# A hybrid block's state-space front in another order: z projected behind x, a decay operand spread on VectorE, and a diagonal operand laid out with heads in pairs

## The chip, the cores and the metric

The kernel runs on all 8 cores of one Trainium2 chip. Each core takes one half (256 tokens) of one of four sequences of 512 tokens, and core pairs share nothing while they run: a core of a second half computes the first half's state for itself. The time is the device time of the slowest core, in microseconds; the median of the runs is what is compared.

## The reference, cut to what matters

The block is a Mamba layer, a mixture-of-experts layer (FFN), a chunked state-space layer (SSD), and the FFN again. The change lies in the SSD layer's front and in how its main part reads one operand:

```python
proj = x @ W_in                       # x: layer-normed rows; W_in: 256 x 1312
z, x_raw, B_mat, C_mat, dt_raw, lambda_raw, theta_raw = split(proj)   # 512, 512, 64, 64, 64, 64, 32
x_raw = silu(x_raw); B_mat, C_mat = rms_norm(...) * bias
dt = clip(softplus(dt_raw + dt_bias), 1e-4, 0.5)
cum = -cumsum(mean(dt) * theta_raw)   # angles; cos and sin of them
B_mat, C_mat = rotate(B_mat, cos, sin), rotate(C_mat, cos, sin)
lam = sigmoid(lambda_raw); alpha = exp(A * dt)
# x_gamma = x*lam; x_beta = shifted x * (1-lam)*alpha; B_shift = shifted B
y = ssd(x_gamma, A, B, C, dt) + ssd(x_beta, A, B_shift, C, dt)        # 64 heads of 8, chunks of 32
y = rms_norm(y) * silu(z)
out = y @ W_out
```

Inside `ssd`, per head and chunk of 32 tokens: `Y_diag[l,p] = sum_s (C_l . B_s) * exp(sum of dA from s to l) * x[s,p]`, and a state (8 x 64 per head) is carried from chunk to chunk.

## The kernel before, in words

Tokens stand in 4 tiles of 128 rows; the last two (m = 0, 1) are the core's own, the first two are only a prefix whose end state is wanted. Five engines run five instruction lists that are written out by hand and meet at semaphores; nothing reorders them, apart from weight loads. PSUM is handed out by a table of numbered uses: use n takes bank n mod 6 and, through the list `was_read`, waits until the sixth use before it has been read.

The front, in TensorE's order (L2078 to L2110): the small columns of `W_in` for each tile (`project_rest`), x (`project_x`), the cumulated angles (`sum_angles`), the shift by one token (`next_token`), sums of the decays (`following_decay`, `running_decay`), z (`project_z`), the decay exponents of the first group of heads (`decays(0, 0)`), the head decays spread over rows (`spread_decay`), B and C turned (`turn_bc`), the prefix state (`prefix_state`), C times B (`c_dot_b`). Then `sequence(m)` goes over four steps j of 16 heads: `decays` fills one of two PSUM banks, ScalarE takes its exponential into `e`, VectorE masks it (`mask`), and `earlier_tokens(m, j)` (L1995) multiplies it with `xbd`, a block-diagonal copy of the weighed x. Between them stand the chunk states, the turned states (`turn_prev`), the part of earlier chunks and, one tile late, `tail(m)` (the output projection and the sum of squares).

`xbd` (128 rows; 2 tiles x 4 chunks x 512) holds, in row block i (32 rows) and chunk c, the 32 tokens of chunk c for the heads with index i modulo 4, and zeros elsewhere, so that one product with a weight of 128 rows x 32 columns (4 heads x 8) serves four heads. VectorE writes the weighed x to `xgw[m]` (`weigh_inside`, L2375), which lies in the buffers of `y` and `y2`, and SyncE's queue copies it block by block: 16 DMAs of 16 KB per tile (L1836). The second tile's DMAs wait for all of the first tile's. `earlier_tokens(m, 0)` waits for the tile's 16, the first `combine` (which overwrites `y`) for the first 16, and ScalarE's first `square` (which overwrites `y2`) for all 32. As a weight, `xbd` is read at a step of HG = 16 elements.

The decay operand `mst` (128 x 2048 per tile, `dA` broadcast along 32 columns, times a mask) is made by GpSimd (`decay_operand`, L1790), for both tiles. The other actors of the front are `rates` (L2326 to L2335), `angles` (L2351 to L2355), `norm_bc` (L2340, L2343), `rotate` (L2384 to L2391, with `weigh`, L2366 and L2367, in its middle) on VectorE, and on ScalarE `trig` (L2183 to L2185), `chunk_decay` (L2189), `take_head_decay` (L2199), `take_z` (L2194) and `take_decay` (L2203), with table loads by hand between them (L83).

## Time and profile before

| | |
|---|---|
| time, 3 runs | 249.85 us median (249.27 to 250.04) |
| the profiled execution | 252.14 us; its slowest core's span 249.5 us, the others 245.6 to 249.0 |
| TensorE busy | 203.8 us, 82% of the span |
| VectorE busy | 181.8 us, 73% |
| ScalarE busy | 118.2 us, 47% |
| GpSimd busy | 94.6 us, 38% |
| DMA queues | 12.30 MB, 49 GB/s on average |
| the SSD layer on this core | from about 156 to 222 us of the span |

All trace times are of core 3, in us from the start of its span. The 2.6 us between the span and the execution's time lie outside of what the engines record. The chain of waits is the path that ended last, followed back through whoever released each step. Busy times of TensorE overlap since matmuls are pipelined; how far one piece of the chain lies from the next says how fast a series of them runs. A matmul of f32 operands shows as two records, so 128 matmuls of `earlier_tokens` are 256.

### The profile page before, as it was taken

How to read it: one execution, taken by the hardware profiler on the slowest of the kernel's cores; microseconds unless marked ns; L12 is line 12 of the kernel's file. 1: busy time of each engine (PE TensorE's matmuls, PEld its weight loads, DVE VectorE, ACT ScalarE, POOL GpSimd, SP SyncE). 2: the span in 40 equal slices, each digit the busy share in tenths (PEclk: the TensorE clock that was granted, in tenths of full speed). 3: DMA queues.
4: the chain of work that ended last, by engine and by line, in shares of the span. 5: the costliest groups of instructions: out<-in, count | busy, mean ns of one | idle time of the engine just before them, and what ended most of it. 6: DMA issues, size and time to landing. Idle time of an engine off the chain costs nothing. (4 is left out here: it accounts for less than half of the span.)

```text
span 249.5 us, 3613 instructions; the slowest of 8 cores (245.6 to 249.5 us)
## 1 busy us (share of the span) xinstructions
PE 203.8 (82%) x1214; PEld 132.8 (53%) x1214; DVE 181.8 (73%) x430; ACT 118.2 (47%) x221; POOL 94.6 (38%) x137
## 2 busy tenths in 40 slices
PE   7469989864776778796899997794998999998981
PEld 6258676321211343432466554652787999974641
DVE  1256499999999989999769797649857648266542
ACT  7203699993676224441157432475671125033340
POOL 7033007755445426547964112217088300102011
PEclk9958999999557587999999999999599999999997
DMA  4869474420202020200000000000010100000000
GB/s 106 240 147 287 144 222 119 128 88 0 84 0 84 3 84 1 84 0 0 0 3 0 1 0 4 0 0 0 8 26 22 25 13 3 3 0 0 0 21 22
DMA packets 11420, 12.30 MB, mean 49 GB/s; under 512 B 3718, under 2 KB 9866, under 8 KB 11402
## 3 DMA queue, kind: packets, MB, share of 16 engines
q1 hardware_dynamic: 11402, 12.08, 16.2%
q8 instruction: 9, 0.15, 0.2%
q14 instruction: 9, 0.07, 0.1%
HBM read 11.25 MB, written 0.29 MB: 46 GB/s over the span
## 5 line engine op out<-in xcount | busy, mean ns | idle before, releaser
L911 POOL TENSOR_TENSOR shared_region<-shared_region,m_c_sb 128x512 f32<-128x512 f32 x32 | 40.5, 1266 | 20.1 <-DVE shared_region L1351 19.9
L1028 PE MATMUL m_yps<-shared_region,ident 128*128 128x512 f32 x64 | 40.9, 729 | 6.1 <-DVE m_y L1362 3.7
L1196 ACT ACTIVATE shared_region<-m_delta,m_a_neg 128x256 f32<-128x256 f32 x64 | 27.5, 496 | 14.0 <-DVE shared_region L1351 11.5
L1028 PEld LDWEIGHTS m_yps<-shared_region,ident 128*128 128x128 f32 x64 | 14.5, 231 | 11.4 <-issue 5.0
L656 DVE SCALAR_TENSOR_TENSOR f_acc<-f_s,f_gate,f_acc 128x256 f32<-128x256 f32 x30 | 14.7, 491 | 3.3 <-ACT f_s L532 2.1
L1018 PE MATMUL m_Bps<-m_bc,m_sel 96*128 96x512 bf16 x22 | 9.5, 438 | 8.9 <-DVE shared_region L1351 8.9
L1351 DVE TENSOR_TENSOR_SCAN shared_region<-shared_region,m_carry,m_Bps 128x256 f32<-128x256 f32 x22 | 15.9, 740 | 0.9
L907 POOL COPY m_carry<-shared_region 128x2 f32<-128x2 f32 x16 | 3.0, 185 | 31.7 <-DVE shared_region L1351 31.7
L1340 DVE TENSOR_TENSOR m_Bps<-m_u,m_Bps 128x512 f32<-128x512 f32 x22 | 14.9, 677 | 0.0
L1351 DVE TENSOR_TENSOR_SCAN shared_region<-shared_region,m_Bps 128x256 f32<-128x256 f32 x22 | 14.1, 674 | 0.8
L479 PE MATMUL m_front<-f_parts,f_zh 128*128 128x512 f16 x48 | 14.3, 379 | 0.4 <-ACT f_s L532 0.4
L1018 PEld LDWEIGHTS m_Bps<-m_bc,m_sel 96*128 96x128 bf16 x22 | 2.3, 104 | 21.8 <-DVE shared_region L1351 20.9
L532 ACT ACTIVATE f_s<-m_front,scale_back 128x512 f32<-128x512 f32 x12 | 8.1, 682 | 11.0 <-PE m_front L482 11.0
L978 PE MATMUL m_front<-m_xc,m_w_conv 128*128 128x256 f32 x32 | 10.3, 492 | 3.3 <-DMA m_conv_b<-in_L_attn_a_conv_b 3.3
L2443 DVE SCALAR_TENSOR_TENSOR s_st<-s_st,s_ecs,s_sps 128x64 f32<-128x64 f32 x32 | 6.5, 274 | 7.7 <-PE s_sps L2011 7.7
L83 ACT ACT_TABLE_LOAD x9 | 11.5, 1283 | 0.2
L1795 POOL TENSOR_TENSOR s_rr<-s_ms,shared_region 128x1 f32<-128x1 f32 x2 | 1.1, 546 | 27.6 <-DVE s_ms L2462 27.6
L978 PEld LDWEIGHTS m_front<-m_xc,m_w_conv 128*128 128x128 f32 x32 | 8.0, 255 | 5.3 <-issue 3.6
L1995 PE MATMUL s_yps<-s_e,shared_region 128*32 128x32 f32 x256 | 10.3, 225 | 0.0
L1995 PEld LDWEIGHTS s_yps<-s_e,shared_region 128*32 128x32 f32 x256 | 9.7, 151 | 0.6 <-issue 0.3
L2210 ACT ACTIVATE s_e<-s_dps 128x512 f32<-128x512 f32 x8 | 4.8, 595 | 9.8 <-PE s_dps L1973 9.8
L479 PE MATMUL m_front<-f_parts,f_zl 128*128 128x512 f16 x24 | 9.1, 379 | 0.0
(400 smaller groups left out, 512.6 us busy)
## 6 DMA issues: line engine op xcount, KB each, us to landing
m_c_sb<-m_c_rows SPq DMA_DIRECT2D x8, 512.0 KB, 3.8
split_whole<-in_L_ffn_expert_w SPq DMA_DIRECT2D x8, 256.0 KB, 8.0
s_w_in<-in_L_attn_b_W_in SPq DMA_DIRECT2D x2, 656.0 KB, 7.0
m_w_conv<-in_L_attn_a_conv_w SPq DMA_DIRECT2D x1, 1024.0 KB, 9.6
x_res<-in_L_attn_a_x SPq DMA_DIRECT2D x2, 256.0 KB, 7.2
m_w_in<-in_L_attn_a_in_proj_w SPq DMA_DIRECT2D x1, 512.0 KB, 6.7
s_w_out<-in_L_attn_b_W_out SPq DMA_DIRECT2D x1, 512.0 KB, 9.7
shared_region<-s_y SPq DMA_DIRECT2D x32, 16.0 KB, 1.8
```

The lines of the kernel that those rows point to most:

```text
L83: self.nc.scalar.activation(self.out[:, self.n:self.n + 1], self.one[:], func)
L479: nc.tensor.matmul(hps, z_part[:, q, k, :], self.weights.parts[:, j, w_part, k, :], start=(k == 0 and z_part is self.zh and w_part == 0), ...
L532: nc.scalar.activation(self.s[:, q, EB * j:EB * (j + 1), :].rearrange("p e n -> p (e n)"), self.h_bank(unit), ACT.Silu, scale=self.scale.b ...
L656: ins = nc.vector.scalar_tensor_tensor(acc, self.s[:, q, e, :], gate, acc, ALU.mult, ALU.add)
L911: nc.gpsimd.tensor_tensor(hc[:, step % NHC], hs[:, step % NHS], bc_mid(c_sb[:, quad % 2, n % NCQ, :], KD), ALU.mult).then_inc(s_hc, 1)
L978: mm = nc.tensor.matmul(bank_of(h, CV)[:, m * TH:(m + 1) * TH], w_conv[:, j, k, m * P:(m + 1) * P], xc[:, k, h * TH + j:h * TH + j + TH], ...
L1018: nc.tensor.matmul(bx[step % len(bx)], sel[:, n, :], bc_mid(bc3[:, h, :], KD), start=True, stop=True).then_inc(s_B, 1)
L1028: nc.tensor.matmul(yps[:].rearrange("p k t -> p (k t)"), ident[:], hc[:, step % NHC].rearrange("p k t -> p (k t)"), start=(n == 0), stop=( ...
L1196: ins = nc.scalar.activation(dA[:, step % NDA, m, :], delta[:, h, m, :], ACT.Exp, scale=a_neg[:, m, n:n + 1])
L1340: nc.vector.tensor_tensor(bank, u[:, h], bank, ALU.mult).then_inc(s_bx, 1)
L1351: ins = nc.vector.tensor_tensor_scan(hs[:, step % NHS, m, :], dA[:, step % NDA, m, :], bx[step % len(bx)][:, m, :], carry[:, n, m:m + 1] i ...
L1995: mm = nc.tensor.matmul(yps[i * Q:(i + 1) * Q, j, c * Q:(c + 1) * Q], xbd[:, m, c].rearrange("p i q g -> p (i q) g")[:, :, NG * j + i], e[ ...
```

## The change

Four things are done. (1) TensorE projects z right behind the angles' sums, before the shift and the decay sums; the bank table is renumbered to fit, `turn_bc` goes ahead of `spread_decay` and `decays(0, 0)`, and the prefix state goes behind `c_dot_b` and `decays(0, 1)`. ScalarE takes z ahead of the exponentials, and two table loads go. (2) VectorE makes tile 0's decay operand, behind the rotation; GpSimd makes the second one later, and `spread_b` first. (3) VectorE normalises and rotates B and C straight behind the angles; the weighing comes behind the rotation, and both `weigh_inside` come later. (4) `xbd` and `xgw` keep two heads side by side innermost: `weigh_inside` becomes two instructions, the DMA's rows of 512 bytes become 8 pieces of 64 bytes each, and the weight is read at a step of 2 elements. Cut to its core (the remaining waits follow the renumbered banks):

```diff
-        xbd = const.xbd.rearrange("p (m c i q g) -> p m c i q g", m=NM, c=NC, g=HG, i=NQ)
+        xbd = const.xbd.rearrange("p (m c g i q b) -> p m c g i q b", m=NM, c=NC, b=2, i=NQ, q=HP)
...
-        ZT, ZT_LAST, CUM, QS, WC, HC, EC, BCT, PS, CBT = 0, 4, 11, 12, 13, 14, 17, 19, 20, 21
-        RE, XP, ZP = (2, 3, 5, 6), (7, 8, 9, 10), (15, 16)
+        ZT, ZT_LAST, CUM, QS, WC, HC, BCT, EC, CBT, PS = 0, 4, 11, 14, 15, 16, 17, 18, 20, 21
+        RE, XP, ZP = (2, 3, 5, 6), (7, 8, 9, 10), (12, 13)
...
-            decay_operand(0)
+            spread_b()
             scale_prefix()
-            spread_b()
             prepare_outer(0)
-            decay_operand(1)
+            last_decay_operand()
             prepare_outer(1)
...
-                        sp.dma_start(xbd[i * Q:(i + 1) * Q, m, c, i], xgw[m][c * Q:(c + 1) * Q, i]
-                                     ).then_inc(s_inner, 16)
+                        sp.dma_start(xbd[i * Q:(i + 1) * Q, m, c, :, i].rearrange("p g q b -> p g (q b)"),
+                                     xgw[m][c * Q:(c + 1) * Q, i].rearrange("p g q b -> p g (q b)")).then_inc(s_inner, 16)
...
-                                              xbd[:, m, c].rearrange("p i q g -> p (i q) g")[:, :, NG * j + i],
+                                              xbd[:, m, c, pair].rearrange("p i q b -> p (i q) b")[:, :, one],
...
             sum_angles()
+            for i in range(NG // GB):
+                project_z(i)
             next_token()
+            pe.wait_ge(s_dA, 1)
             following_decay()
             running_decay()
-            for i in range(NG // GB):
-                project_z(i)
-            decays(0, 0)
+            turn_bc()
             for i in range(NG // GB):
                 spread_decay(i)
-            turn_bc()
+            decays(0, 0)
+            c_dot_b()
+            decays(0, 1)
             prefix_state()
-            decays(0, 1)
-            c_dot_b()
...
             trig()
+            for i in range(NG // GB):
+                take_z(i)
             primer.load(act, ACT.Exp)
             chunk_decay()
             take_head_decay()
-            primer.load(act, ACT.Silu)
-            for i in range(NG // GB):
-                take_z(i)
-            primer.load(act, ACT.Exp)
...
-                nc.vector.tensor_tensor(
-                    xgw[m].rearrange("p i q g -> p g i q"), xg[:, TB + m, :].rearrange("p (g i q) -> p g i q", i=NQ, q=HP),
-                    heads(gw[:, TB + m, :].rearrange("p (g i) -> p g i", i=NQ)), ALU.mult).then_inc(s_g, 1)
+                for b in range(2):
+                    ins = nc.vector.tensor_tensor(
+                        xgw[m].rearrange("p i g q b -> p b g i q")[:, b],
+                        xg[:, TB + m, :].rearrange("p (g b i q) -> p b g i q", b=2, i=NQ, q=HP)[:, b],
+                        heads(gw[:, TB + m, :].rearrange("p (g b i) -> p b g i", b=2, i=NQ)[:, b]), ALU.mult)
+                ins.then_inc(s_g, 1)
+
+            def first_decay_operand():
+                dve.wait_ge(s_dA, 1)
+                nc.vector.tensor_tensor(mst[:, 0], bc_last(dA[:, TB, :], Q), bc_mid(mask_rs[:], H), ALU.mult).then_inc(s_mst, 1)
...
-            seen_later()
-            weigh_inside(0)
             norm_bc()
             rotate()
+            seen_later()
+            weigh()
+            first_decay_operand()
+            take_bc()
+            weigh_inside(0)
+            own_weights()
             weigh_inside(1)
-            take_bc()
-            own_weights()
             take_prefix_state()
```

On VectorE, from the last step of the angles (L2355) on, the order before was (`s_gw` is the weight of each head, `s_y` the home of the weighed x, `s_zn` the rotation's products, `s_br` the rotated B and C):

```order
L2355 TENSOR_SCALAR s_arg<-s_arg 128x128
L2359 TENSOR_TENSOR s_gw<-s_pp,s_yps 128x256
L2375 TENSOR_TENSOR s_y<-s_xg,s_gw 128x16x32
L2340 TENSOR_TENSOR s_bsq<-s_rest,s_brr 128x512
L2343 TENSOR_TENSOR s_bsq<-s_bsq,s_row 128x512
```

The same place now, further along, where the first weighed x is written (`s_mst` is the decay operand):

```order
L2397 TENSOR_TENSOR s_br<-s_zn 128x8x32
L2359 TENSOR_TENSOR s_gw<-s_pp,s_fps 128x256
L2366 TENSOR_TENSOR s_ww<-s_ww,s_gw 128x128
L2367 SCALAR_TENSOR_TENSOR s_ww<-s_ww,keep_factor,s_gw 128x128
L2384 TENSOR_TENSOR s_mst<-s_dA,shared_region 128x2048
L2411 COPY s_bT<-s_ops 64x256
L2412 COPY shared_region<-s_ops 64x4x32
L2411 COPY s_bT<-s_ops 64x256
L2412 COPY shared_region<-s_ops 64x4x32
L2376 TENSOR_TENSOR s_y<-s_xg,s_gw 128x8x4x8 x2
```

The instruction that writes tile 0's weighed x, and with it the start of the 32 DMAs, has moved from second behind the angles to behind the normalising, the rotation, the weighing, the new operand and the four copies of `take_bc`.

On ScalarE, behind the sine and cosine, the order before was (`s_ww` and `s_hd` are decays, `s_szT` is silu of z, `s_ecs` the spread decays):

```order
L2185 ACTIVATE s_th<-s_kk,shared_region 128x128
L83 ACT_TABLE_LOAD
L83 ACTIVATE primer_out<-primer_one 128x1
L2189 ACTIVATE s_ww<-s_fps 128x256
L2199 ACTIVATE s_hd<-s_fps 64x256
L83 ACT_TABLE_LOAD
L83 ACTIVATE primer_out<-primer_one 128x1
L2194 ACTIVATE s_szT<-s_mps,scale_back 128x512
L2194 ACTIVATE s_szT<-s_sps,scale_back 128x512
L83 ACT_TABLE_LOAD
L83 ACTIVATE primer_out<-primer_one 128x1
L2203 ACTIVATE s_ecs<-s_ops 128x512
```

and is now:

```order
L2187 ACTIVATE s_th<-s_kk,shared_region 128x128
L2196 ACTIVATE s_szT<-s_yps,scale_back 128x512
L2196 ACTIVATE s_szT<-s_fps,scale_back 128x512
L83 ACT_TABLE_LOAD
L83 ACTIVATE primer_out<-primer_one 128x1
L2191 ACTIVATE s_ww<-s_mps 128x256
L2201 ACTIVATE s_hd<-s_sps 64x256
L2205 ACTIVATE s_ecs<-s_yps 128x512
```

Both takings of z stand ahead of one table load, and two loads with their small activations are gone.

## Rows read from the trace of the kernel before

**Rows 1.** The chain of waits, 170 to 222 us: start, length, engine, tile, line, records.

```profile
by line: PE s_yps L1995 19.1%; PE s_dps L1973 11.5%; DVE s_v L2335 7.3%; PE s_ops L2041 6.7%; PE s_sps L2011 5.4%; PE s_mps L1891 4.4%; DVE s_st L2443 3.9%; PE s_yps L1986 3.6%; PE s_fps L1944 3.3%; PE s_mps L2053 3.3%; PE s_sps L1891 2.5%;
...
171.16 3.82 DVE s_v L2335
175.03 1.22 PE s_yps L1907 x2
...
181.40 1.31 PE s_sps L1891 x12
...
188.57 0.69 PE s_mps L1934 x61
...
195.79 2.41 PE s_yps L1995 x64
...
209.39 1.73 PE s_mps L2053 x8
211.12 0.79 PE s_mps L2056 x8
...
215.91 2.39 PE s_yps L1995 x64
```

**Rows 2.** Instructions in order of time, VectorE and GpSimd: start, length, then the instruction.

```profile
170.71 0.42 DVE L2334 TENSOR_TENSOR s_pp<-s_dt,s_le 128x256 f32<-128x256 f32 x1
170.87 3.82 POOL L1790 TENSOR_TENSOR s_mst<-s_dA,shared_region 128x2048 f32<-128x2048 f32 x1 [1.57 <-DVE s_dA L2333]
...
189.54 3.71 POOL L1790 TENSOR_TENSOR s_mst<-s_dA,shared_region 128x2048 f32<-128x2048 f32 x1
...
192.54 1.26 DVE L2424 TENSOR_TENSOR s_e<-s_e,s_cbm 128x512 f32<-128x512 f32 x1
```

**Rows 3.** Busy time by stretch, with granted clock, DMA share and GB/s at the end.

```profile
92.00:95.00 3.00, 1.25 (x3) 0.40 (x3) 2.91 (x5) 0.91 (x2) 1.80 (x2) 1.00 0.01 3
...
177.00:179.00 2.00, 2.00 (x10) 1.59 (x9) 1.90 (x3) 1.97 (x4) 0.00 (x0) 0.50 0.00 0
...
178.50:189.00 10.50, 10.50 (x125) 8.74 (x126) 7.42 (x19) 7.28 (x14) 6.06 (x6) 0.89 0.10 24
```

**Rows 4.** Groups of TensorE's weight loads and of VectorE, by form: busy us, mean ns.

```profile
L1995 PEld LDWEIGHTS s_yps<-s_e,shared_region 128*32 128x32 f32 x256 | 9.7, 151 | 0.6 <-issue 0.3
L1934 PEld LDWEIGHTS s_mps<-shared_region,s_bT 128*32 128x32 f32 x64 | 0.7, 109 | 0.1
...
L2375 DVE TENSOR_TENSOR s_y<-s_xg,s_gw 128x512 f32<-128x512 f32 x2 | 2.0, 1024 | 0.1
L2343 DVE TENSOR_TENSOR s_bsq<-s_bsq,s_row 128x512 f32<-128x512 f32 x1 | 0.7, 692 | 0.0
```

**Rows 5.** SyncE's queue in order of time.

```profile
10.25 0.59 SPq L836 DMA_DIRECT2D m_a_log<-in_L_attn_a_A_log  x1
31.76 0.80 SPq L171 DMA_DIRECT2D f_w_r<-in_L_ffn_router_w  x1
178.51 0.61 SPq L1836 DMA_DIRECT2D shared_region<-s_y  x1
...
187.81 0.58 SPq L1836 DMA_DIRECT2D shared_region<-s_y  x1
189.71 1.73 SPq L1836 DMA_DIRECT2D shared_region<-s_y  x2
```

**Rows 6.** The instructions of line L1836: all 32, and their time to landing.

```profile
L1836 SPq DMA_DIRECT2D shared_region<-s_y x32: 508/575/1182, 178.5 to 200.1; - x32
...
DMA to landing us min/median/max: 1.8/1.8/2.5
```

**Rows 7.** ScalarE in order of time.

```profile
176.92 0.40 ACT L2185 ACTIVATE s_th<-s_kk,shared_region 128x128 f32<-128x128 f32 x1
177.34 1.28 ACT L83 ACT_TABLE_LOAD   x1
...
178.75 0.37 ACT L2189 ACTIVATE s_ww<-s_fps 128x256 f32<-128x256 f32 x1
```

More of the change, by code:

```diff
@@ L1657, in phase_ssd_ffn @@
         y2 = sb("y2", [P, NG, P])
-        xgw = [home[:].rearrange("p g t -> p (g t)").rearrange("p (i q g) -> p i q g", i=NQ, q=HP) for home in (y, y2)]
+        xgw = [home[:].rearrange("p g t -> p (g t)").rearrange("p (i g q b) -> p i g q b", i=NQ, q=HP, b=2) for home in (y, y2)]
         gT = bsq[:].rearrange("p a n -> p (a n)").rearrange("p (g t) -> p g t", g=NG)
@@ L1723, in phase_ssd_ffn @@
         s_x = sem("x_updated")
-        ZT, ZT_LAST, CUM, QS, WC, HC, EC, BCT, PS, CBT = 0, 4, 11, 12, 13, 14, 17, 19, 20, 21
-        RE, XP, ZP = (2, 3, 5, 6), (7, 8, 9, 10), (15, 16)
+        ZT, ZT_LAST, CUM, QS, WC, HC, BCT, EC, CBT, PS = 0, 4, 11, 14, 15, 16, 17, 18, 20, 21
+        RE, XP, ZP = (2, 3, 5, 6), (7, 8, 9, 10), (12, 13)
         was_read = [(s_zl, 1), (s_zl, 2), (s_rest, 1), (s_rest, 2), (s_zl, 3), (s_rest, 3), (s_rest, 4),
-                    (s_xg, 1), (s_xg, 2), (s_xg, 3), (s_xg, 4), (s_arg, 1), (s_g, 1), (s_dcs, 1), (s_hcs, 1),
-                    (s_sz, 1), (s_sz, 2), (s_ecs, 1), (s_ecs, 2), (s_bT, 4), (s_z0, 1), (s_cbm, 1)]
+                    (s_xg, 1), (s_xg, 2), (s_xg, 3), (s_xg, 4), (s_arg, 1), (s_sz, 1), (s_sz, 2), (s_g, 1), (s_dcs, 1),
+                    (s_hcs, 1), (s_bT, 4), (s_ecs, 1), (s_ecs, 2), (s_cbm, 1), (s_z0, 1)]
         front_banks = [yps[:].rearrange("p g t -> p (g t)"), fps[0][:], fps[1][:], mps[:],
@@ L1786, in spread_b, with last_decay_operand @@
                 ins.then_inc(s_bm, 1)
-            def decay_operand(m):
+            def last_decay_operand():
                 pool.wait_ge(s_dA, 1)
-                nc.gpsimd.tensor_tensor(mst[:, m], bc_last(dA[:, TB + m, :], Q), bc_mid(mask_rs[:], H),
+                pool.wait_ge(s_mst, NM - 1)
+                nc.gpsimd.tensor_tensor(mst[:, NM - 1], bc_last(dA[:, NT - 1, :], Q), bc_mid(mask_rs[:], H),
                                         ALU.mult).then_inc(s_mst, 1)
@@ L1993, in earlier_tokens @@
                 for i in range(NG):
+                    pair, one = divmod(NG * j + i, 2)
                     for c in range(NC):
                         mm = nc.tensor.matmul(yps[i * Q:(i + 1) * Q, j, c * Q:(c + 1) * Q],
-                                              xbd[:, m, c].rearrange("p i q g -> p (i q) g")[:, :, NG * j + i],
+                                              xbd[:, m, c, pair].rearrange("p i q b -> p (i q) b")[:, :, one],
                                               e[:, j, i, c * Q:(c + 1) * Q], start=False,
@@ L2005, in chunk_states @@
                         pe.wait_ge(s_bm, 1)
-                        pe.wait_ge(s_sz, NG // GB)
+                        pe.wait_ge(s_hcs, 1)
                 wait_if(pe, s_rs, 2 * NC * (2 * m + pair))
@@ L2019, in turn_prev @@
                     if m == 0:
-                        pe.wait_ge(s_bT, 4)
+                        pe.wait_ge(s_ecs, NG // GB)
                 else:
@@ L2025, in turn_prev @@
                     if m == 0:
-                        pe.wait_ge(s_ecs, 1)
+                        pe.wait_ge(s_bT, 4)
                 out = (fps[0], ops[:].rearrange("p g t -> p (g t)"))[pair]
@@ L2048, in tail @@
                 if m == 0:
-                    pe.wait_ge(s_cbm, 1)
+                    pe.wait_ge(s_z0, 1)
                 wait_if(pe, s_x, m)
@@ L2118, in _ @@
             ffn.router(pe, F0)
-            pe.wait_ge(s_z0, 1)
+            pe.wait_ge(s_cbm, 1)
             ffn.experts(pe, F0, 0)
@@ L2387, in rotate @@
                 nc.vector.tensor_tensor(rt[:, 3], x2, cosb, ALU.mult).then_inc(s_rt, 1)
-                weigh()
                 dve.wait_ge(s_rt, 1)
```

## The prediction

> **What bounds the kernel now.** The page comes first: TensorE is busy for 82% of the span, no engine is full. The chain of waits in the layer that changes [rows 1] then names the piece that ends last. It sits on VectorE for 3.82 us at 171.16 and hardly leaves TensorE from 175.03 on. What VectorE does there is a multiplication of 128x256, and its twin just ahead took 0.42 us; the instructions in order of time show why: GpSimd's decay operand ran from 170.87 for 3.82 us, and VectorE came free when it ended [rows 2]. A second case is the mask at 192.54, 1.26 us long, which ends 0.55 us behind GpSimd's second operand (189.54 + 3.71 = 193.25) [rows 2]. Both read two operands in SBUF. So on this core VectorE is held while a GpSimd instruction runs.
>
> TensorE pays twice: 3.8 us without work, and then a clock of 0.50 [rows 3], the lower of its two levels, 1.2 GHz, under which the decay sums and half of z run; the other half, at 181.40, takes 1.31 us at full clock [rows 1]. Behind that, `earlier_tokens` is the largest line: 19.1% of these 52 us, 9.9 us for 256 records, the 64 at 195.79 spaced 37.7 ns [rows 1].
>
> **The change part by part.** I lay the new order out in time, with durations from the rows.
>
> *The stall goes.* `qq` costs 0.42 us as its twin did, and ends at 171.6. Angles took 1.45 us before (174.90 to 176.35), so 173.05. Normalising is two instructions of 0.69 (174.5), and sine and cosine end at 174.05 (0.95 us in all), in time. Rotation is four products and two sums at a step of 0.34 us: 176.6, against 182.3 before. TensorE projects z at once behind the angles' sum, at full clock: 2 x 1.31 us [rows 1], ending at 173.9; the shift and decay sums end at 175.75.
>
> *ScalarE.* Two loads of 1.28 us go [rows 7], with 0.2 us each of small activations. The two takings of z (0.69 us) end at 175.45, the load at 176.75; `ww` is ready at 177.2, `hd` at 177.6, some 1.9 us earlier than before.
>
> *The operand on VectorE.* No row shows this one. Nearest: 0.42 us for 256 columns [rows 2] and 0.69 for 512 [rows 4], 1.05 ns a column more, so 2048 columns cost 2.3 us; the lower end is that, the upper GpSimd's own 3.8 [rows 2], if the engines meet. I take 2.3. It stands behind `weigh`, which waits 0.6 us for GpSimd's `spread_b`: 178.55 to 180.85. Behind it queue `take_bc` (1.55 us, to 182.4) and `weigh_inside(0)`.
>
> *`weigh_inside`.* One instruction of 1.02 us [rows 4] becomes two of 256 columns: between 0.42 each, the rate of plain operands, and 0.6 if the step still costs. I take 1.0 in all, and 0.7 us for meeting GpSimd's `scale_prefix`. It ends at 184.1. Before, it ended at 178.5.
>
> *The DMAs are now late.* This is what replaces the stall. The first DMA went out at 178.51, the sixteenth at 187.81: a step of 0.62 us on SyncE's queue [rows 5]. It landed 1.8 us later [rows 6], at 189.6, and the second tile's first one went out at 189.71 [rows 5]. TensorE only wanted them at 195.79 [rows 1], 6.2 us of slack. Now the first goes out at 184.15, 5.6 us later, so nearly all of this slack is used.
> Each DMA also falls into 256 pieces instead of 32. From 178.5 to 189.0 the DMA engines were busy for 0.10 of their time [rows 3]: 10.5 x 16 x 0.10 = 16.8 us for 17 DMAs of 32 pieces, 31 ns a piece. If a piece of 64 bytes costs as much, a DMA takes 256 x 0.031 / 16 = 0.50 us, under the step of 0.62; if it costs half, 0.25. Issuing does not seem to follow the number of pieces: a table of 256 pieces of 64 bytes took 0.59 us, one of 256 pieces of 32 bytes 0.80 [rows 5]. So the step is between 0.60 and 0.80; I take 0.62, the same queue's own, and a landing in 2.1 us for 1.8. Tile 0 lands at 184.15 + 15 x 0.62 + 2.1 = 195.6; tile 1, 12.9 us behind (12.7 before), at 208.6.
>
> *What TensorE finds.* `spread_decay` ends at 179.45, `decays(0, 0)` waits for the operand and ends at 181.75, then `c_dot_b`, the second decays and the prefix state: 185.75. `chunk_states(0, 0)` starts there, against 189.27 before. But GpSimd's second operand runs from 188.3 to 192.0, and VectorE's first mask waits for it, then the carried states: `turn_prev` at 193.1, `own_token` ends at 194.4. With the DMAs, `earlier_tokens` starts at 195.6: 0.2 us earlier than before. The 5 us of the front are gone.
>
> *The weight at a step of 2.* Here is the gain I count on. Two groups have the same form, a weight of 128x32 and 32 columns: at a step of 16 elements a load lasts 151 ns, contiguous 109 [rows 4]. Their spacing is 37.7 and 0.69 / 61 = 11.3 ns [rows 1]. The second, though, changes its quarter of the array with every product and can overlap there, whereas `earlier_tokens` stays in one for four. For products that do not overlap, eight records of 256 columns in 1.73 us [rows 1] give 0.84 ns a column, 27 ns for 32. The ends are therefore 37.7 (no gain) and 11.3; I take 27, since the loop's order stays as it is. That is 256 x 27 = 6.9 us in place of 9.9, so 3.0 us, all of it on TensorE's path, where nothing else is late: VectorE's masks stand ready by 196.3.
> The Trainium skill, "SBUF — State Buffer", section "Door 1: The DMA port swizzle", says that SBUF is read in lines of 16 bytes and wants at least two hits a line; a step of 16 f32 elements gets one, a step of 2 gets two. By that rule the whole load penalty goes; without it the sum would be 0.2 us instead of the sum below. The 42 ns between the two groups agree with it.
>
> *The sum.* Start of `earlier_tokens` 0.2 us, weights 3.0 us, total 3.2. One wait comes near: the tail's first half ends at 209.25, and its second needs `square`, that is tile 1's DMAs (208.6) plus 0.65, so it follows at 209.3 with nothing lost. The last piece of `earlier_tokens`, at 218.3 before, ends at 215.1. The chain behind it (combining, FFN) is not touched and shifts whole. The profiled execution took 252.14 us (span 249.5 and 2.6 outside); 3.2 less is 248.9. It is 2.3 us above the median of the runs, so I set the difference against the median: 249.85 - 3.2 = 246.6.
>
> **The rivals.**
> *A, the load keeps the pace of the contiguous group* (11.3 ns). Then 256 x 11.3 ns = 2.9 us are left of 9.9, but tile 0's gain meets `square`, which waits for the DMAs until 209.3, and the FFN's first turn waits for VectorE's normalising (about 213.4). The end moves to 213.4: 4.9 us, 245.0. The 109 ns load speaks for it, the loop's order against.
> *B, the step is not what costs*: the 37.7 ns belong to four products in one quarter. Then only the 0.2 us stay: 249.6, no difference. The load's 151 ns against 109 speak against it.
> *C, slower than before: pieces of 64 bytes stretch the DMAs.* Place: the 32 DMAs from 184.15. At a step of 0.80, as the other table's [rows 5], and landing in 2.5 us, tile 0 lands at 198.7, tile 1 at 213.9; `square` ends at 214.6 and the tail at 215.4 against 211.9 [rows 1], 3.5 late, of which tile 1's 128 records give 1.4 back: 2.1 us slower, 252.0. It decides from a step of about 0.76 (the tail may end at 211.9 + 1.4; less its 0.8 and `square`'s 0.65, tile 1 must land by 211.85, that is within 27.7 us for 30 steps, two landings and 0.75 between the tiles). The 31 ns a piece speak against it.
> The Trainium skill, "DMA: Bandwidth & Descriptors", section "Specifications", puts line rate at 512 bytes and up and says that below it the engine reads, changes and writes. Were each piece to take twice 31 ns in consequence, the engines would need 0.99 us a DMA, and tile 1 would land at about 217: some 5 us slower, 255. No row here has such a write into SBUF by itself.
> *D, TensorE's clock falls again.* It stands idle in the new front in pieces of 0.5 to 2 us (175.75, 179.45, 191.1, 194.4). In 92 to 95 it was busy for 1.25 of 3 us at a clock of 1.00 [rows 3]; the idle of 3.8 us cost half the clock for about 5.7 us. Should that happen ahead of 195.6, 2.8 us are lost: 249.4.
>
> **How the numbers follow.** Forecast 0.45 (245.4 to 248.2, from the start of the DMAs, known to 1 us, and the ends of the weight's cost); A 0.15; B 0.13; C 0.19, the strong form included; D 0.08. Under 0.3% (0.75 us), about the least that a measurement of this kernel tells from none, are B and D. Faster: the forecast and A, 0.60; the same: B and D, with a little of C, 0.22; slower 0.18. The range reaches from just beyond A, 244.4, to the middle of C, 251.6; beyond it lie some 0.1 above and a little below.
>
> **What would show it.** VectorE's `qq` at 0.4 us; TensorE's clock at 1.00 from 171 to 182; z's projections at 171.3; the new operand near 2.3 us; the first L1836 DMA near 184, a step of 0.62, and TensorE waiting for a DMA ahead of its first `earlier_tokens` near 195.6; 64 of its records in 1.7 us; tile 1's last landing near 208.6. I am wrong if those 64 still take 2.4 us (B), if the DMA step is over 0.76 us (C), or if the first DMA goes out much earlier than 183, in which case the front's gain would show in the end after all.

## The result, and the profile after

| | before | after |
|---|---|---|
| median of 13 runs | 250.04 us (249.27 to 251.73) | 248.20 us (247.26 to 249.83) |
| ratio to before | 1 | 0.9929, 95% interval 0.9905 to 0.9952 |
| the profiled execution | 252.14 us | 248.20 us |
| its slowest core and span | core 3, 249.5 us | core 4, 246.3 us |

The changed kernel is 1.8 us faster, where 3.2 were forecast. Some executions of any kernel fall into a slower state of the chip; every ratio here and below is taken without them. To set traces beside each other, times below are often counted from one point that no edit touches, the first product of the angles' sums (L1898), at 170.19 us in before and 168.94 in after. From there the first `earlier_tokens` starts at 25.5 us in before and 25.9 in after, and the FFN's first turn behind the layer (L446) at 48.04 and 46.16. The difference of 1.88 us is about the gain of the medians (1.84), so it lies in this stretch. These are the slowest cores; the medians over all eight cores of the two executions are 47.71 and 46.24 us, 1.47 apart.

The front first. VectorE's instructions in order of time in after (start, duration, line, operation, operands):

```profile
169.92 0.42 DVE L2335 TENSOR_TENSOR s_v<-s_dt,s_pp 128x256 f32<-128x256 f32 x1
...
176.08 0.70 DVE L2367 SCALAR_TENSOR_TENSOR s_ww<-s_ww,keep_factor,s_gw 128x128 f32<-128x128 f32 x1
176.70 2.28 DVE L2384 TENSOR_TENSOR s_mst<-s_dA,shared_region 128x2048 f32<-128x2048 f32 x1
...
180.44 2.00 DVE L2376 TENSOR_TENSOR s_y<-s_xg,s_gw 128x256 f32<-128x256 f32 x2
```

`qq` takes 0.42 us, where it took 3.82 [rows 2]. The new operand takes 2.28. The second instruction of `weigh` (L2367) takes 0.70. The two instructions of `weigh_inside(0)` take 2.00 together while GpSimd's `scale_prefix` (to 180.94) and its next multiplication (180.90 to 182.16) run beside them; in e1 below, the same two take 0.76.

The chain of waits of after (start, duration, who), where [rows 1] showed GpSimd's shadow on VectorE and then TensorE:

```profile
182.47 0.74 SPq L1836
...
183.26 0.61 SPq L1836
...
184.56 1.09 SPq L1836
...
192.24 0.60 SPq L1836
...
192.88 1.96 DMA shared_region<-s_y
...
194.88 1.89 PE s_yps L1996 x64
196.78 2.01 PE s_dps L1973 x8
198.78 0.67 PE s_ops L2032 x4
...
200.30 1.09 PE s_dps L1973 x8
...
207.68 0.44 PE s_fps L2032 x4
...
211.62 1.48 PE s_yps L1996 x62
```

From 182.47 to 194.84 the chain lies on SyncE's queue: 16 DMAs at a step of 0.65 us, one of them 0.5 longer, and 1.96 from the start of the last one (192.88) to its landing. Then TensorE takes over, but slowly: the same 64 records of `earlier_tokens` take 1.89 us here and 1.48 at 211.62, eight of `decays` 2.01 against 1.09, four of `turn_prev` 0.67 against 0.44. The windows of after say why (busy microseconds and instructions of each engine, TensorE's granted clock, the DMA share, GB/s):

```profile
core 4: us, PE busy (x) PEld busy (x) DVE busy (x) ACT busy (x) POOL busy (x), PEclk, DMA share, GB/s
171.00:178.00 7.00, 6.02 (x40) 4.69 (x37) 6.72 (x15) 4.70 (x11) 2.38 (x3) 1.00 0.00 0
179.00:182.00 3.00, 2.97 (x72) 2.73 (x72) 2.88 (x6) 0.60 (x1) 3.00 (x3) 0.50 0.00 0
...
191.00:195.00 4.00, 0.15 (x4) 0.12 (x4) 1.68 (x3) 0.26 (x1) 0.00 (x0) 1.00 0.21 23
195.00:197.00 2.00, 2.00 (x65) 1.94 (x65) 0.00 (x0) 0.00 (x0) 0.00 (x0) 0.68 0.14 15
197.00:199.00 2.00, 2.00 (x10) 2.00 (x10) 0.00 (x0) 0.00 (x0) 0.00 (x0) 0.50 0.17 22
199.00:201.00 2.00, 2.00 (x41) 1.79 (x41) 0.00 (x0) 1.08 (x2) 0.00 (x0) 0.97 0.27 33
```

The clock stands at 1.00 from 171 to 178, where z is now projected. It is 0.50 (1.2 GHz) from 179 to 182, behind an idle of 1.1 us ahead of `decays(0, 0)`, and it falls again between 195 and 199, behind a stretch in which TensorE had 0.15 us of work in 4. The waits say what TensorE stood idle for in both places (who waited for whom: us in total, times, longest):

```profile
PE s_yps L1996 <- DMA shared_region<-s_y: 3.9, 1, 3.9
PE s_dps L1973 <- DVE s_mst L2384: 1.1, 1, 1.1
```

The long one is for the DMAs. All eight cores of this execution waited there, for 2.2 to 4.4 us, and on seven of them the clock fell behind it. Core 5 waited 3.33 us and kept 1.00: its first 64 records took 1.54 us (the seven: 1.75 to 2.32), and from the first of them to the FFN's turn it took 18.7 us, where the seven took 19.9 to 20.3. So inside one execution the fallen clock cost 1.1 to 1.5 us. Core 3 waited only 2.2 us and lost its clock, so the length of the wait alone does not decide whether it falls.

### The profile page after: what moved, and what is told of

The parts are those of the page before. It is cut to its first block and busy times, and to the rows that moved or that the text cites. A ratio compares the mean times of both kernels' runs of the same rounds, so it can differ in the third digit from the quotient of the medians.

```text
span 245.5 us, 3613 instructions; the slowest of 8 cores (241.4 to 246.3 us)
## 1 busy us (share of the span) xinstructions
PE 196.5 (80%) x1214; PEld 127.7 (52%) x1214; DVE 182.1 (74%) x433; ACT 115.0 (47%) x217; POOL 92.1 (38%) x136
## 5 line engine op out<-in xcount | busy, mean ns | idle before, releaser
L1028 PE MATMUL m_yps<-shared_region,ident 128*128 128x512 f32 x64 | 39.4, 704 | 5.8 <-DVE m_y L1362 3.4
L1028 PEld LDWEIGHTS m_yps<-shared_region,ident 128*128 128x128 f32 x64 | 13.9, 222 | 11.3 <-issue 5.0
L479 PE MATMUL m_front<-f_parts,f_zh 128*128 128x512 f16 x48 | 15.1, 398 | 0.4 <-ACT f_s L532 0.4
L1973 PE MATMUL s_dps<-shared_region,s_mst 128*128 128x128 f32 x64 | 10.5, 316 | 1.1 <-DVE s_mst L2384 1.1
L978 PE MATMUL m_front<-m_xc,m_w_conv 128*128 128x256 f32 x32 | 9.0, 442 | 2.6 <-DMA m_conv_b<-in_L_attn_a_conv_b 2.6
L1996 PE MATMUL s_yps<-s_e,shared_region 128*32 128x32 f32 x256 | 7.2, 210 | 4.4 <-DMA shared_region<-s_y 4.4
L1973 PEld LDWEIGHTS s_dps<-shared_region,s_mst 128*128 128x128 f32 x64 | 9.5, 222 | 1.8 <-DVE s_mst L2384 1.5
L978 PEld LDWEIGHTS m_front<-m_xc,m_w_conv 128*128 128x128 f32 x32 | 7.1, 228 | 4.1 <-issue 2.9
```

The source lines that it names most:

```text
L479: nc.tensor.matmul(hps, z_part[:, q, k, :], self.weights.parts[:, j, w_part, k, :], start=(k == 0 and z_part is self.zh and w_part == 0), ...
L978: mm = nc.tensor.matmul(bank_of(h, CV)[:, m * TH:(m + 1) * TH], w_conv[:, j, k, m * P:(m + 1) * P], xc[:, k, h * TH + j:h * TH + j + TH], ...
L1028: nc.tensor.matmul(yps[:].rearrange("p k t -> p (k t)"), ident[:], hc[:, step % NHC].rearrange("p k t -> p (k t)"), start=(n == 0), stop=( ...
L1973: mm = nc.tensor.matmul(dps[:, j % 2, i, :], mst[:, m, hg * NQ:(hg + 1) * NQ, :].rearrange("p h s -> p (h s)"), tri_c[:].rearrange("p c t ...
L1996: mm = nc.tensor.matmul(yps[i * Q:(i + 1) * Q, j, c * Q:(c + 1) * Q], xbd[:, m, c, pair].rearrange("p i q b -> p (i q) b")[:, :, one], e[: ...
```

## The experiments

Each was timed in turns with before on one chip; the two columns of trace times come from one profiled execution each, of its slowest core; where the other cores differ, the text says so. The before medians were 250.95 us for e1 to e4, 250.22 for e5 to e8, 250.89 for e9 and e10, 249.97 for e11 and e12, so ratios are compared, not times.

| kernel | what it is | median us | ratio (95%) | first `earlier_tokens`, from L1898 | first FFN turn, from L1898 |
|---|---|---|---|---|---|
| before | | 250.04 | 1 | 25.5 | 48.0 |
| after | the change | 248.20 | 0.9929 (0.9905 to 0.9952) | 25.9 | 46.2 |
| e1 | before + layout | 247.34 | 0.9841 (0.9809 to 0.9873) | 25.5 | 44.2 |
| e2 | before + order | 250.77 | 1.0000 (0.9979 to 1.0021) | 25.2 | 49.0 |
| e3 | after, TensorE kept busy | 249.56 | 0.9954 (0.9928 to 0.9979) | 26.3 | 47.1 |
| e4 | after, weighed x first | 245.22 | 0.9768 (0.9746 to 0.9790) | 22.9 | 41.6 |
| e5 | after, weighed x behind operand | 247.80 | 0.9896 (0.9871 to 0.9921) | 27.3 | 46.0 |
| e6 | before, quarters in turn | 244.84 | 0.9799 (0.9766 to 0.9832) | 25.4 | 42.7 |
| e7 | e4, quarters in turn | 242.58 | 0.9696 (0.9670 to 0.9723) | 22.9 | 39.9 |
| e8 | before, operand behind `qq` | 252.54 | 1.0089 (1.0061 to 1.0118) | 27.1 | 49.6 |
| e9 | e7, front kept busy | 242.90 | 0.9686 (0.9641 to 0.9732) | 21.9 | 40.6 |
| e10 | e1, quarters in turn | 243.85 | 0.9715 (0.9673 to 0.9757) | 25.3 | 41.8 |
| e11 | e3 + other buffer | 247.35 | 0.9891 (0.9845 to 0.9937) | 26.1 | 44.8 |
| e12 | e9 + other buffer | 240.86 | 0.9627 (0.9583 to 0.9671) | 21.9 | 38.2 |

### The two halves of the change apart: e1 and e2

e1 keeps before's order and takes the layout alone; e2 takes the order and keeps before's layout. The core of e1 against before (the operand of `xgw` and `weigh_inside` follow):

```diff
-        xbd = const.xbd.rearrange("p (m c i q g) -> p m c i q g", m=NM, c=NC, g=HG, i=NQ)
+        xbd = const.xbd.rearrange("p (m c g i q b) -> p m c g i q b", m=NM, c=NC, b=2, i=NQ, q=HP)
...
-                                              xbd[:, m, c].rearrange("p i q g -> p (i q) g")[:, :, NG * j + i],
+                                              xbd[:, m, c, pair].rearrange("p i q b -> p (i q) b")[:, :, one],
```

> The kernel before with the new layout alone (pairs innermost, step of 2, two weighing instructions); order of the front untouched. Theory 1 (the changed kernel gains by the weight's step and loses most of the front to late DMAs and a fallen clock): each 64 records of earlier_tokens take about 1.5 us for 2.4, the first DMA stays near 178.5 and lands long before it is wanted, so 256 records give about 3.8 us: 246.2 where before is 250.0, ratio 0.985, better than the changed kernel's 0.993. Theory 2 (the gain is the front's; the step of the weight matters little once the clock is at full): ratio 0.998 to 1.0. Theory 3 (64-byte pieces cost DMA time): the step of SyncE's queue goes above 0.62 us.

> The changed kernel with the old layout (step of 16, rows of 512 bytes, one weighing instruction). Theory 1: the front is as fast as in the changed kernel, the DMAs start 4 to 5 us late, TensorE waits about 3.5 us ahead of the first earlier_tokens and its clock falls; nothing is left of the front's gain and the clock costs 1.5 us: 0.3 + 1.5 = 1.8 us slower than before, ratio 1.007, range 1.000 to 1.010. Theory 2: as fast as the changed kernel, 0.993.

The layout alone gives 1.6%, more than both halves together; the order alone gives nothing. e1's chain still has the stall, and `earlier_tokens` at full clock from the first of its records:

```profile
171.54 3.82 DVE s_v L2336
...
196.13 1.50 PE s_yps L1996 x61
...
211.32 1.48 PE s_yps L1996 x63
```

The weights are also what the same line's own durations show. The group L1995 of before against L1996 of e1 is the same product with a load of 151 ns [rows 4] against (minimum, median, maximum, first and last start):

```profile
L1996 PEld LDWEIGHTS s_yps<-s_e,shared_region x256: 106/112/118, 196.1 to 214.6; 128*32 128x32 f32 x128
```

The records stand 37.7 ns apart in [rows 1] and 1.48 / 63 = 23.5 ns here. The layer ends 3.8 us earlier, with the same start: this is what the weights are worth. e1 also settles the price of the pieces. A window of 11 us over the first row of DMAs, as [rows 3] had one of 10.5:

```profile
178.60:189.60 11.00, 11.00 (x135) 9.21 (x134) 7.24 (x20) 7.76 (x14) 6.16 (x6) 0.88 0.21 22
```

The window holds 16 DMAs: the seventeenth went out at 190.41. 11 x 16 x 0.21 = 37 us for 16 x 256 pieces is 9.0 ns for one of 64 bytes. The window of [rows 3] holds 16 too, not 17 as the prediction counted, since the seventeenth went out at 189.71 [rows 5]; that makes 33 ns for a piece of 512 bytes, and the trace's own records have 29. The engines are busy twice as long, and SyncE's queue still sets the step.

e2's chain shows the other half by itself:

```profile
192.04 1.78 DMA shared_region<-s_y
...
193.86 2.48 PE s_yps L1995 x64
196.34 2.01 PE s_dps L1973 x8
```

It waits for the DMAs too (2.68 us), at before's DMA layout, so the wait does not come from the 64-byte pieces. On this core `decays` behind it is at half clock, and the layer ends 0.9 us later than before. The other seven cores waited 1.2 to 2.9 us, kept the clock at 1.00, and end at 47.1 to 47.8 us, about with before's 47.7 to 48.05. So most of the 1.8 us of loss that was expected for e2 did not come, and the ratio is 1.0000, at the edge of the expected range. A fall of the clock needs no 64-byte pieces, as this one core shows, but of these two kernels it was the rule in after alone, where the waits were longer.

### Is it the clock? e3 and e11

e3 puts 15 products of the identity on a free bank ahead of the first `earlier_tokens`, in after.

```diff
                         own_token(m)
+                        if m == 0:
+                            pe.wait_ge(s_z0, 1)
+                            keep_busy(nc, mps[:, 0:P], ident, 15)
                         earlier_tokens(m, 0)
```

> The changed kernel with 15 idle products of 128x128 (about 3.3 us) between own_token(0) and the first earlier_tokens, so that TensorE works through its wait for the DMAs. Theory 1: the wait is bound by the DMAs, so the filler costs nothing and the clock stays at 1.00: the first 64 records fall from 1.89 to 1.5 us, the decays behind from 2.01 to 1.1, the turning from 0.67 to 0.44, together 1.5 us; ratio 0.987 where the changed kernel has 0.993. Rival: the clock fell for another reason and the filler only delays: 0.993 or above.

Inside the window it did its work: the clock is 1.00 where after had 0.68.

```profile
191.00:195.00 4.00, 3.79 (x34) 3.60 (x33) 1.90 (x3) 0.67 (x2) 0.15 (x1) 1.00 0.24 26
195.00:197.00 2.00, 1.49 (x65) 1.45 (x65) 0.00 (x0) 0.00 (x0) 0.00 (x0) 1.00 0.07 8
```

The time did not follow: 0.9954 lies in the range that was expected for the rival (0.993 or above), and not at 0.987. The clock was at 1.00 on all eight cores, the first 64 records took 1.54 us on each, and still the median core's FFN turn came at 46.1 us, where after has 46.2. ScalarE's waits show what came next:

```profile
ACT s_y L2230 <- DMA shared_region<-s_y: 4.4, 1, 4.4
...
PE s_mps L2057 <- ACT s_y L2230: 1.8, 1, 1.8
```

The first `square` overwrites `y2`, the buffer of tile 1's weighed x, so it waits for all 32 DMAs. In after this wait was 1.0 us and cost TensorE nothing; here it is 4.4 us, with one landing that took 3.43 us and two steps of 1.5 us in the queue, and TensorE's part of the tail waits 1.8 us for it. On all cores this wait is 2.3 to 4.7 us, against 1.0 to 2.4 in after. e11 tests that: tile 1's weighed x is kept in the first prefix tile of `xg`, which is dead once GpSimd has scaled it.

```diff
-        xgw = [home[:].rearrange("p g t -> p (g t)").rearrange("p (i g q b) -> p i g q b", i=NQ, q=HP, b=2) for home in (y, y2)]
+        xgw = [home.rearrange("p (i g q b) -> p i g q b", i=NQ, q=HP, b=2) for home in (y[:].rearrange("p g t -> p (g t)"), xg[:, 0, :])]
...
                 act.wait_ge(s_y, m + 1)
-                if m == 0:
-                    act.wait_ge(s_inner, 16 * NC * NQ * NM)
...
                     dve.wait_ge(s_g, 1)
+                else:
+                    dve.wait_ge(s_xpre, 1)
```

> The clock-holding products as in the run that held the clock ahead of earlier_tokens; in addition tile 1's weighed x is spread from the prefix's dead x (xg, tile 0) instead of y2, and so square no longer waits for the 32 DMAs. If that run's 1.5 us of held clock (the first earlier_tokens at 1.54 us for 64, decays at 1.16) were given back by square's 4.4 us wait for tile 1's DMAs, they reach the end now: 2.0 to 2.5 us under the changed kernel, ratio to before near 0.984. Rival: the wait only moves, since TensorE's first earlier_tokens of tile 1 needs the same DMAs; it would then stand ahead of that line for 1 us or more and the ratio stays at 0.995 to 0.990.

The layer now ends 2.3 us earlier than in e3 and 1.3 earlier than in after, where the low clock had cost 1.56. The medians over eight cores say the same: 44.9 us, against 46.1 and 46.2, with the clock at 1.00 on all eight. Of the DMAs this is left:

```profile
PE s_yps L1996 <- DMA shared_region<-s_y: 0.5, 1, 0.5
```

By time e11 is at 0.9891, nearer to the rival's 0.990 than to the expected 0.984, and its interval still touches after's and e3's. The traces carry the point; the times only allow it. After with the other buffer alone was not run, so the 1.0 us that `square` waited there is not parted from the clock's share.

### Is it the late DMAs? e4 and e5

e4 moves one call: `weigh_inside(0)` ahead of `weigh`, the operand and `take_bc`. e5 moves it ahead of `take_bc` alone.

```diff
             seen_later()
+            weigh_inside(0)
             weigh()
...
             take_bc()
-            weigh_inside(0)
             own_weights()
```

> The changed kernel with tile 0's weighing moved ahead of weigh, the decay operand and take_bc, straight behind seen_later. The first DMA then goes out near 176.9 on the changed kernel's axis, 5.6 us earlier, and tile 0 lands near 188.9, ahead of 190.9 where TensorE wants it; the operand ends 1.1 us later and pushes the decays and what follows by up to 1.1 us. Theory 1: the first earlier_tokens starts near 191.5 instead of 194.9, the clock stays up (1.5 us), and tile 1's DMAs land near 201.5, no longer met by square: 4.5 to 5 us faster than the changed kernel, ratio 0.974. Rival: the path through the operand, the carried states and GpSimd's second operand ends just behind the DMAs, so that only 1 to 2 us come: 0.987.

> The changed kernel with tile 0's weighing right behind the decay operand and ahead of take_bc (in e4 it stood ahead of weigh and the operand). The operand ends 1.3 to 1.7 us earlier than in e4, the first DMA goes out 2.3 us later, so tile 0 lands about 21.7 us behind the start of the angles' sum, TensorE wants it about 21.3 behind. Theory 1 (the later of the two ends decides): both nearly meet, 0 to 1 us faster than e4, ratio 0.973 to 0.977. Rival: TensorE idles in front of the first earlier_tokens, its clock falls, and 1 to 2 us are lost against e4: 0.982.

e4 is 1.6% better than after. The wait for DMAs has gone from TensorE's list, on all eight cores, the clock is 1.00 from 190 to 197, and `earlier_tokens` starts 3.1 us earlier. What it could not mend is the low clock in the front, where TensorE waits 1.8 us for the operand:

```profile
178.94 2.21 DVE s_mst L2384
...
181.19 2.08 PE s_dps L1973 x8
...
193.29 1.48 PE s_yps L1996 x62
```

e5 was expected at 0.973 to 0.977, with a rival at 0.982; at 0.9896 it missed both. Its layer ends where after's does (0.2 us earlier in the trace, 0.3% by time). It sends the DMAs out earlier but delays `take_bc`, so that TensorE waits twice in the front, 1.1 us for the operand and 1.8 for `take_bc`, and runs at half clock for 12 us (0.50 to 0.57 on four of the eight cores; there `earlier_tokens` starts near 27.3 us, on the others near 25):

```profile
179.00:182.00 3.00, 1.70 (x8) 1.41 (x7) 2.94 (x5) 0.60 (x1) 2.92 (x3) 0.50 0.00 0
182.00:186.00 4.00, 3.51 (x76) 3.45 (x76) 2.82 (x7) 0.39 (x1) 2.52 (x2) 0.50 0.22 25
186.00:191.00 5.00, 5.00 (x21) 4.64 (x21) 0.58 (x2) 0.21 (x1) 4.58 (x3) 0.50 0.20 23
```

### What of the weight's cost is the step, what the quarter? e6, e7 and e10

`earlier_tokens` goes over four heads groups i (each its own 32 columns of the array, a quarter) and, inside, four chunks c. The loops are swapped, so that each product takes another quarter than the one ahead of it: e6 in before, e10 in e1, e7 in e4.

```diff
-                for i in range(NG):
-                    for c in range(NC):
+                for c in range(NC):
+                    for i in range(NG):
```

> The kernel before with the loops of earlier_tokens swapped (chunk outside, quarter of the array inside), everything else as it was, the weight at its step of 16 elements. If the step sets the pace, 64 records still take about 2.4 us: ratio 1.000. If four products in one quarter set it (rival B), they fall towards the 0.7 us of c_dot_b: up to 6.8 us faster, 0.973.

> e4 with the loops of earlier_tokens swapped in the same way, so the weight is read at a step of 2 and the quarter changes with every product. If 1.48 us for 64 records is what products of one quarter cost that cannot overlap, they fall to 0.7 to 0.8 us, 3 us over all 256 records: ratio 0.965 where e4 has 0.977. If the pace is set by loading weights whatever the quarter, it stays near 1.5 us: 0.977.

> The kernel before with its own order of the front, the new layout and the swapped loops. Records at 12 ns as in e7; the front is as slow as before, its DMAs wait for nobody. Against e7 the front's gain is missing (2.7 us between e1 and e4 before loops were swapped), but square's wait of 2.9 us for tile 1's DMAs is missing too, since all of the front is later. Theory 1 (two ends, the later decides): part of the front's gain was already eaten in e7, so e10 is only 1 us behind it: ratio 0.973. Rival (gains add): 0.984 - 0.011 for the loops gives 0.973 as well but then the first earlier_tokens to the FFN's first turn must shrink by as much as the records, 6.5 us against before; with the wait it shrinks by less.

Two lines in e6 are worth as much as the whole new layout: 0.9799 against e1's 0.9841, with intervals that overlap. The 0.973 that was expected if the quarter alone set the pace was not reached. The loads are as slow as ever, but the records stand closer (TensorE by line in e6, then the 64 records at the layer's start in time):

```profile
L1995 PEld LDWEIGHTS s_yps<-s_e,shared_region x256: 131/154/169, 194.2 to 211.3; 128*32 128x32 f32 x128
```

```profile
194.21 1.34 PE L1995 MATMUL s_yps<-s_e,shared_region 128*32 128x32 f32 x64
```

```profile
192.54 0.77 PE L1996 MATMUL s_yps<-s_e,shared_region 128*32 128x32 f32 x64
```

The pace of one record, from the longest groups in the chains:

| | stays in a quarter for four | quarters in turn |
|---|---|---|
| step 16 | 2.41 / 64 = 37.7 ns (before) | 1.11 / 60 = 18.5 ns (e6) |
| step 2 | 1.48 / 63 = 23.5 ns (e1) | 0.77 / 64 = 12.0 ns (e7) |

The step takes the pace to 0.62 of what it was, the turns to 0.49, and both together to 0.32: they multiply. The Trainium skill, "TensorE: Matmul & The Clock Gate", section "Part 3: Packing small matmuls — row/col tiling", tells of products in different column tiles running at the same time and has 2.38 times for three of them, with 512 columns moved. Here four, with 32 columns, give 2.0 times, at either step.

e10 against e7 compares before's front with e4's once the weights are cheap: 0.9715 and 0.9696, with intervals that overlap. The traces part them by 1.9 us (1.7 by the medians over eight cores), and in e7 `square` waits 2.9 us for DMAs, in e10 not at all on this core and 1.5 and 1.8 us on two others.

### Could the stall have been had off more simply? e8

GpSimd's operand waits for `qq` instead of `dA`, one line in before.

```diff
             def decay_operand(m):
-                pool.wait_ge(s_dA, 1)
+                pool.wait_ge(s_qq, 1)
```

> The kernel before with one word changed: GpSimd's first decay operand waits for qq (s_qq) instead of dA, so it starts 0.5 us later, behind the multiplication that it held for 3.8 us. Layout and order untouched. Theory 1: the front starts TensorE 3.4 us earlier, its clock stays at 1.00 (2.8 us more), tile 0's DMAs go out 2 us earlier and are not waited for: 4 to 5 us faster, ratio 0.982. Rival: VectorE is held a little later all the same, at the weighing or the normalising, and only 1 us comes: 0.996.

It is slower than before by 0.9%, where 1.8% faster was expected and 0.4% by the rival. VectorE's instructions in time, and GpSimd's beside them:

```profile
169.94 0.42 DVE L2335 TENSOR_TENSOR s_v<-s_dt,s_pp 128x256 f32<-128x256 f32 x1
170.28 0.28 DVE L2351 TENSOR_SCALAR s_kk<-s_ops 128x128 f32<-128x128 f32 x1
170.60 3.63 DVE L2352 TENSOR_SCALAR s_kk<-s_kk 128x128 f32<-128x128 f32 x1
```

```profile
170.44 3.70 POOL L1790 TENSOR_TENSOR s_mst<-s_dA,shared_region 128x2048 f32<-128x2048 f32 x1 [2.35 <-DVE s_v L2335]
```

`qq` is free, and the stall stands on L2352, two instructions on, which reads a single operand from SBUF. It ends 0.09 us behind GpSimd's (170.44 + 3.70 = 174.14, 170.60 + 3.63 = 174.23). The Trainium skill, "SBUF — State Buffer", section "Who interferes with whom", names `tensor_scalar` among the operations that can take the port pair shared with GpSimd, which then blocks the later one for the whole instruction; the trace agrees. In this run the stall only moved. It ends later than before's (5.3 us from L1898 against 4.8), and TensorE, which now had `qq` early, stood idle behind it instead: 1.96 us for `s_hd` and 2.08 us for `s_xpre`, with the clock at 0.50 from 180 to 186. All of the 1.6 us by which its layer is longer lie ahead of `earlier_tokens` (27.1 us against 25.5).

### The rest of the front's clock: e9 and e12

e9 is e7 with eight products of the identity ahead of `decays(0, 0)`, so that the front keeps its clock. e12 adds e11's buffer.

```diff
                 spread_decay(i)
+            pe.wait_ge(s_dcs, 1)
+            keep_busy(nc, mps[:, 0:P], ident, 8)
             decays(0, 0)
```

> e7 with 8 idle products of 128x128 (about 1.8 us) ahead of decays(0, 0), where TensorE stood idle for 1.8 us waiting for the decay operand and its clock then read 0.50 for about 3.5 us. Theory 1 (the clock costs TensorE 1.3 to 1.7 us there): the clock stays at 1.00, decays(0, 0) takes 1.06 us for 2.07, and what of it is not covered by other waits reaches the end: 0.5 to 1.5 us faster than e7, ratio 0.964 to 0.968. Rival: VectorE's order sets the start of the first earlier_tokens, not TensorE, or square's wait for tile 1's DMAs (2.9 us in e7) eats it: 0.970, as e7.

> The fastest order with quarters in turn, the front's clock held, and tile 1's weighed x in the same free home. If square's wait of 4.5 us for the DMAs was what took the front's 1 us back, the tail of tile 0 ends up to 2.5 us earlier and the ratio goes from 0.969 to 0.960 to 0.964. Rival: TensorE's first earlier_tokens of tile 1 takes the wait over, or ScalarE's square was never ahead of the end: 0.967 to 0.970, no difference.

The clock was held in e9 (1.00 from 178 to 186, where e7 had 0.80 and 0.77) on seven of the eight cores; on core 3 it fell while the idle products ran. `earlier_tokens` came 1 us earlier, and nothing was left of it at the end: 0.9686, beside e7's 0.9696. ScalarE's wait grew to

```profile
ACT s_y L2229 <- DMA shared_region<-s_y: 4.5, 1, 4.5
```

In e12, where `square` waits for no DMA, both take effect. TensorE's part of the chain:

```profile
181.07 0.76 PE s_fps L1934 x61
181.83 1.09 PE s_dps L1973 x8
...
190.75 0.77 PE s_yps L1996 x62
...
201.09 1.73 PE s_mps L2054 x8
```

The layer ends at 38.2 us, 2.4 earlier than in e9 and 9.8 earlier than in before, and on all eight cores alike, where e9 has 38.8 to 41.4. At 0.9627 (240.86 us), within the expected 0.960 to 0.964, e12 has the lowest ratio here; it lies below e7 by 0.7%, with intervals that just touch, and below e9 by 0.6%, with intervals that overlap.

## Why the prediction was right, and where not

The direction was right, the size was 1.4 us too large, and 248.20 lies inside the range. It also lies nearer to rival D's 249.4 than to the forecast's 246.6, and D's mechanism is what came. That the sum holds as well as it does is in part luck: the weights gave 0.8 us more than forecast, and that hides half of what the clock cost. Step by step, times from L1898:

| step | forecast | measured |
|---|---|---|
| `qq`, new operand | 0.42, 2.3 us | 0.42, 2.28 |
| `weigh_inside(0)`, alone and with GpSimd beside it | 1.0, 1.7 | 0.76 (e1), 2.00 |
| first DMA out | 14.0 | 13.5 |
| fifteen steps, landing | 9.3, 2.1 | 10.41, 1.96 |
| tile 0 landed | 25.4 | 25.9 |
| `own_token` done | 24.2 | 22.1 |
| start of `earlier_tokens` against before | -0.2 | +0.41 |
| weights | -3.0 | -3.81 (e1) |
| clock behind the wait | 0 | +1.56 |
| sum | -3.2 | -1.84 |

**The front** went as worked out: stall gone, z at full clock, and nearly none of it reaches the end because the DMAs start 5.2 us later than before (5.6 forecast). e2 and e4 show that: the order alone gives 1.0000, and the same order with `weigh_inside(0)` first is 1.6% better.

**The DMAs' row** of 16 was 1.1 us too short: the common step is 0.65 us and not 0.62, the first is 0.79, and one is 0.5 us longer than the others. Since the first DMA went out 0.4 us earlier than forecast and the landing was 0.1 shorter, tile 0 came 0.5 us late. Rival C, that 64-byte pieces would stretch the DMAs to a step beyond 0.76, did not come: e1 and after keep 0.64 to 0.65 at 9.0 ns a piece. (Its strong form would, by the prediction's own terms, put tile 1 at about 218.8 and not 217: 184.15 + 30 x 0.99 + 4.2 + 0.75.) That form went by what the Trainium skill, "DMA: Bandwidth & Descriptors", section "Specifications", says of transfers under 512 bytes. The engines do move fewer bytes in a nanosecond with the small pieces, 64 / 9.0 = 7 against 512 / 29 = 18, but a piece costs less and not twice as much, and a whole DMA costs the engines 9.0 x 256 / 16 = 144 ns, far below the step.

**The weights** were mis-sized: 27 ns a record forecast, 23.5 measured. The value was taken from products of 256 columns that run one behind the other, and the end of 11.3 ns was put down to the step and the quarter together without saying how much belongs to which. Rival B (it is the quarter, not the step) was half true: e6 gets 18.5 ns at the old step. Rival A's 11.3 ns needs both, and e7 has it, at 12.0. The rule in the Trainium skill of two hits in a line of 16 bytes ("SBUF — State Buffer", section "Door 1: The DMA port swizzle") agrees with the load itself, 151 ns to 112; the pace follows the loop's order as well.

**The step that failed** is the one on what TensorE finds at 191 to 195. GpSimd's second operand was put at 188.3, 18.1 us from L1898, and made VectorE's masks and `own_token` late; the prediction shows no working for that 188.3. In after it started at 15.6:

```profile
184.52 3.89 POOL L1791 TENSOR_TENSOR s_mst<-s_dA,shared_region 128x2048 f32<-128x2048 f32 x1
```

So TensorE was done 2.1 us earlier than forecast and waited for the DMAs for 3.85 us instead of 1.2. That wait made rival D true, which had a chance of 0.08 and a price of 2.8 us; it cost 1.56 (0.41 on the first records, 0.92 on `decays`, 0.23 on `turn_prev`). Core 5 of the same execution, where the clock stayed, and e3 with e11 bear the mechanism out: with the clock held and `square` free, 1.3 us come back in the traces. The clock in the front, 0.50 from 179 to 182, was also said to be 1.00 and was not; an idle of 1.4 us ahead of it had been laid out (1.08 came) and thought harmless.

The traces also point to where the long steps and late landings come from, which no forecast here had. Beside the queue that carries the DMAs, the profile lists two of the kind `instruction`. In after, one packet of 16 KB on such a queue starts at 184.29, 0.27 us ahead of the long step at 184.56, and lasts 0.93 us; in e3 one starts at 207.61, 1.0 us behind the issue of the DMA that took 3.43 us to land. Over all cores of all fourteen traces there are 204 steps above 0.9 us within the rows (the change from tile to tile left out), and 182 of them have such a packet inside or up to 0.5 us ahead. No run varied it, so the cause is likely and not shown.

## What to carry to other kernels

When a stall on the critical path goes, ask of each step that is pushed back in the same edit what it starts: here a short multiplication, moved behind a long one, made 16 queued DMAs late, so that a TensorE that was ready 3.4 us earlier (22.1 us from the origin against 25.5) started no earlier; that one call put first was worth 1.6%. A wait of some microseconds on TensorE can be paid twice, the second time in clock behind it (seven cores of eight in after, one of eight in e2), so the idle should be worked out from both sides: when the data come, and when TensorE is really done with what is ahead. For narrow weights look at the loop's order first: here, alternating the array's quarters cost two lines and gave as much as a new layout with eight times the DMA pieces.

## What the runs showed of the hardware

- Pieces of 64 bytes between places in SBUF cost the DMA engines 9.0 ns each (e1), pieces of 512 bytes 29 ns (before, record by record); a DMA of 256 small pieces left SyncE's queue at a step of 0.65 us, one of 32 large ones at 0.62.
- For f32 weights of 128x32 a step of 16 elements against 2 costs 151 against 112 ns a load, and the pace of products goes from 37.7 to 23.5 ns, or with quarters in turn from 18.5 to 12.0.
- TensorE's granted clock was 0.50 behind an idle of 1.08 us ahead of `decays(0, 0)` and behind the 3.85 us ahead of `earlier_tokens` (after), but stayed at 1.00 behind 3.33 us on another core of the same execution. Fifteen idle products (e3, e11) kept it at 1.00 in the second place on all cores; eight kept it in the first on fifteen cores of sixteen (e9, e12).
- A VectorE `tensor_scalar` of 128x128 with one operand in SBUF lasted 3.63 us while a GpSimd multiplication of 3.70 us ran (e8): not only instructions that read two are held.
- Steps above 0.9 us of SyncE's queue fell together with a 16 KB packet of an `instruction` queue in 182 of 204 cases.
